# Product of adj ahead, reordered starts of the steps, and a threshold from the largest excluded candidate

**Profile.** One profiled execution on the slowest core, in us unless ns is written; L12 is line 12 of the kernel. 1 busy time (PEld: TensorE's weight loads), 2 busy tenths in 40 slices (PEclk: granted clock), 3 DMA queues, 4 the chain that ended last, 5 costly groups with the idle time before them and its releaser, 6 DMA issues.

```text
span 1933.3 us, 26058 instructions
## 1 busy us (share of the span) xinstructions
PE 1606.6 (83%) x8028; PEld 1189.3 (62%) x8028; DVE 1714.3 (89%) x4163; ACT 1375.9 (71%) x1551; POOL 1204.4 (62%) x2362
## 2 busy tenths in 40 slices
PE   5479999899999899998828939876997898899985
PEld 2156777676776676777306727654775676676765
DVE  6799999999999999994459989999999998999978
ACT  4587888788888688883277828765886787787841
POOL 0666666266666366661278847765887688788841
PEclk9689999899999999999868969988999899899998
DMA  5145555355554445556002202221222222222243
GB/s 187 44 175 175 183 173 169 122 181 177 171 174 170 161 166 175 176 188 232 6 1 91 94 1 93 94 87 35 85 85 82 93 88 93 64 90 83 81 138 97
DMA packets 67237, 231.06 MB, mean 120 GB/s; under 512 B 6672, under 2 KB 28368, under 8 KB 62160
## 3 DMA queue, kind: packets, MB, share of 16 engines
q1 hardware_dynamic: 61824, 161.50, 25.8%
q10 hardware_dynamic: 5200, 67.29, 9.4%
HBM read 216.45 MB, written 12.32 MB: 118 GB/s over the span
## 4 chain that ended last, share of the span: by engine, by line
DVE 55%; POOL 19%; issue 11%; PE 9%; ACT 5%; DVEq 1%; DMA 1%; POOLq 0%; ACTq 0%
DVE small L1070 11%; DVE below L1065 10%; DVE bufs L1026 8%; DVE bufs L1223 7%; POOL g L855 3%; DVE window L1088 3%; DVE small L1087 3%; PE ps_adj L474 2%; PE ps_turn L450 2%; POOL top_of L901 1%; PE ps_logits L415 1%; DVE bad_any L1053 1%; ACT unused L636 1%; POOL g L897 1%; ACT bufs L624 1%
## 5 line engine op out<-in xcount | busy, mean ns | idle before, releaser
L656 ACT ACTIVATE probs_t<-ps_turn 128x512 f32<-128x512 f32 x512 | 288.6, 597 | 318.6 <-PE ps_turn L450 305.4
L450 PE MATMUL ps_turn<-eye_sb,bufs 128*128 128x128 f32 x2048 | 325.6, 304 | 210.5 <-DVE bufs L1223 168.4
L461 PE MATMUL ps_att<-probs_t,xa 128*128 128x256 f32 x1920 | 429.9, 382 | 1.4 <-ACT probs_t L656 1.4
L450 PEld LDWEIGHTS ps_turn<-eye_sb,bufs 128*128 128x128 f32 x2048 | 239.3, 152 | 303.8 <-DVE bufs L1223 187.6
L461 PEld LDWEIGHTS ps_att<-probs_t,xa 128*128 128x128 f32 x1920 | 360.0, 190 | 90.9 <-issue 42.4
L1070 DVE MAX8 small<-below 128x8 f32<-128x256 f32 x1040 | 346.2, 410 | 2.2
L1065 DVE SCALAR_TENSOR_TENSOR below<-bufs,top_of 128x4096 f32<-128x4096 f32 x65 | 291.4, 4482 | 42.0 <-POOLq L902 32.5
L426 PE MATMUL ps_logits<-k_sb,q_sb 64*128 64x512 f32 x1024 | 265.6, 636 | 59.4 <-DVE bufs L1026 59.3
L1026 DVE TENSOR_SCALAR_CACHE_REDUCE bufs<-ps_logits 128x1024 f32<-128x1024 f32 x256 | 301.4, 1211 | 9.1 <-PE ps_logits L426 8.2
L1223 DVE SCALAR_TENSOR_TENSOR bufs<-bufs,tests 128x4096 f32<-128x4096 f32 x64 | 286.7, 4479 | 12.6 <-remote 5.9
L624 ACT ACTIVATE bufs<-bufs,neg_max 128x2048 f32<-128x2048 f32 x128 | 254.6, 1993 | 16.3 <-DVE neg_max L1032 16.3
(11 more groups left out here) (232 smaller groups left out, 2117.6 us busy)
## 6 DMA issues: line engine op xcount, KB each, us to landing
adj_buf<-adj_t SPq DMA_DIRECT2D x256, 512.0 KB, 4.5
xf<-adj ACTq DMA_DIRECT2D x32, 2048.0 KB, 8.0
z_sum<-z_pair SPq DMA_DIRECT2D x30, 128.0 KB, 1.8
xa<-x SPq DMA_DIRECT2D x8, 256.0 KB, 5.6
bufs<-x SPq DMA_DIRECT2D x1, 2048.0 KB, 18.3
x_shifted<-bufs SPq DMA_DIRECT2D x1, 2048.0 KB, 6.2
xa_next<-fin SPq DMA_DIRECT2D x16, 128.0 KB, 2.0
xf_next<-fin SPq DMA_DIRECT2D x16, 128.0 KB, 2.1
```

The source lines that it names most:

```text
L450: mm = pe.transpose(ps_turn[:, f % 2, j * P:(j + 1) * P], bufs[:, buf, blk * P:(blk + 1) * P], eye_sb[:])
L461: mm = pe.matmul(ps_att[:, 0:2 * P], xa[:, j, :], probs_t[:, j, :], start=(j == 0), stop=(j == NT - 1))
L656: act.activation(probs_t[:, 4 * f:4 * f + 4, par * P:(par + 1) * P], ps_turn[:, f % 2, :].rearrange("p (j i) -> p j i", i=P), ACT.Copy).th ...
```

**Timings so far.**

| | before |
|---|---|
| median of 3 runs | 1939.28 us (1938.28 to 1939.47) |
| profiled execution: time, span | 1935.1 us, 1933.3 us |
| busy: TensorE, VectorE, ScalarE, GpSimd | 83%, 89%, 71%, 62% |
| 120 to 500 us (step 0): busy TensorE, VectorE, GpSimd | 354.10, 363.94, 229.63 us |
| 1050 to 1450 us (step 1): busy TensorE, VectorE, GpSimd | 320.17, 375.49, 283.75 us |
| first guesses and tests of a window (L1065, L1100) | 65, 72 |
| the two bounds (L1072, L1073), mean of one | 195, 204 ns |

**Reference program.**

```python
h = relu(layernorm(x))                       # x: 4096 x 128
R = adj + eye; R = R / R.sum(-1, keepdims)   # adj: 4096 x 4096
for n in range(2):
    # top-p attention, p = 0.9
    q = Xa @ W1.T @ W2.T;  k = Xa @ W3.T
    probs = softmax(q @ k.T)                 # 4096 x 4096
    # sorted falling: keep an entry while the sum of those ahead of it is < 0.9
    A = probs * mask;  A = A / A.sum(-1)
    Xf = R @ Xf;  Xa = A @ Xa
    Z = Z + Xf @ U1[n].T + Xa @ U2[n].T
return x + layernorm(h + Z) * g + b
```

**Patch.**

- The window keeps the threshold as `next_below`, the largest candidate that is left out, and masks with `>`; before, it was `cut_test`, the smallest one kept, and `>=`. The test has three comparisons instead of four; `lack` and `least` come from one operation with `off_total`, which GpSimd computes for each tile.
- `adj_product` of pair p + 1 runs where that of pair p ran; that of pair 0 runs before the loop. `adj_out_t` has two buffers.
- At the start of a step, two chunks of logits of tile 0 come before the moments, tile 3 is taken before the first search, GpSimd's power of -0.5 becomes a root on ScalarE and a reciprocal on VectorE, and in step 1 the last guess of tile 0 comes before the first of tile 1.
- `x_shifted` lies in another buffer, and its addition runs at the end of `build_qk` of step 0.

```diff
@@ -89,7 +89,7 @@
         att_t = sb("att_t", [P, 2 * P])
-        adj_out_t = sb("adj_out_t", [P, 2 * P])
+        adj_out_t = sb("adj_out_t", [P, 2, 2 * P])
@@ -130,7 +130,7 @@
         z_last = bufs[:, 2, 0:BUFS * D].rearrange("p (t d) -> p t d", d=D)
-        x_shifted = bufs[:, 3, :].rearrange("p (t d) -> p t d", d=D)
+        x_shifted = probs_t[:, 8:24, :].rearrange("p a b -> p (a b)").rearrange("p (t d) -> p t d", d=D)
@@ -154,6 +154,8 @@
         minus_half = sb("minus_half", [P, 1])
+        dropped = sb("dropped", [P, 2])
+        off_total = sb("off_total", [P, BUFS, 2])
@@ -172,6 +174,9 @@
         var_ready = sem("var_ready")
+        spread_known = sem("spread_known")
+        sd_ready = sem("sd_ready")
+        inv_sd_ready = sem("inv_sd_ready")
@@ -251,7 +256,7 @@
         guess_order = ([(0, t, m) for t in range(NT) for m in range(GUESSES[0])] +
-                       [(1, 0, 0), (1, 0, 1), (1, 1, 0), (1, 0, 2), (1, 1, 1)] +
+                       [(1, 0, 0), (1, 0, 1), (1, 0, 2), (1, 1, 0), (1, 1, 1)] +
@@ -305,14 +310,17 @@
                 if step == 0:
+                    sp.dma_start(x_shifted, x).then_inc(x_reloaded, 16)
                     load_adj(0, 0, range(AB))
-                    sp.dma_start(x_shifted, x).then_inc(x_reloaded, 16)
...
                     sp.dma_start(xs_dram, x_shifted).then_inc(x_saved, 16)
+                load_adj(step, 0, range(AB, AC))
+                load_adj(step, 1, range(AB))
                 for p in range(PAIRS):
-                    load_adj(step, p, range(AB, AC))
-                    if p < PAIRS - 1:
-                        load_adj(step, p + 1, range(AB))
+                    if p + 1 < PAIRS:
+                        load_adj(step, p + 1, range(AB, AC))
+                    if p + 2 < PAIRS:
+                        load_adj(step, p + 2, range(AB))
@@ -343,7 +351,7 @@
             pe.wait_ge(loaded_w, 16 * 5)
-            pe.wait_ge(consts, 4)
+            pe.wait_ge(consts, 6)
@@ -486,7 +494,7 @@
                 width = 2 * D if step == 0 else D
-                for b, (src, ready) in enumerate(((att_t, att_copied), (adj_out_t, adj_copied))):
+                for b, (src, ready) in enumerate(((att_t[:], att_copied), (adj_out_t[:, p % 2, :], adj_copied))):
@@ -497,10 +505,12 @@
                 gram_of_keys(step)
+                pe.wait_ge(q_copied, NB * (step + 1))
+                pe.wait_ge(k_copied, NB * (step + 1))
+                logits_of(step, 0, range(0, 2))
                 moments_of(step)
-                pe.wait_ge(k_copied, NB * (step + 1))
-                for t in range(2):
-                    logits_of(step, t)
+                logits_of(step, 0, range(2, NC))
+                logits_of(step, 1)
@@ -508,31 +518,31 @@
                     pe.wait_ge(xf_last_loaded, 16)
+                logits_of(step, 3)
+                adj_product(step, 0, range(AC))
...
                     p, odd = t // 2, t % 2
-                    ahead = t + 3 < NT
+                    ahead = t > 0 and t + 3 < NT
+                    more = odd and p + 1 < PAIRS
...
                         logits_of(step, t + 3, range(0, 2))
-                    if odd:
-                        adj_product(step, p, range(0, AC // 2))
-                    elif p > 0:
+                    if more:
+                        adj_product(step, p + 1, range(0, AC // 2))
+                    elif not odd and p > 0:
...
                         logits_of(step, t + 3, range(2, NC))
-                    if odd:
-                        adj_product(step, p, range(AC // 2, AC))
-                        if p > 0:
-                            finish(step, p - 1)
-                    elif p > 0:
+                    if more:
+                        adj_product(step, p + 1, range(AC // 2, AC))
+                    if odd and p > 0:
+                        finish(step, p - 1)
+                    elif not odd and p > 0:
                         att_product(step, p - 1, range(NT // 2, NT))
-                adj_product(step, PAIRS - 1, range(0, 2))
                 turn(step, NT - 2)
-                adj_product(step, PAIRS - 1, range(2, 4))
                 finish(step, PAIRS - 2)
-                adj_product(step, PAIRS - 1, range(4, AC))
@@ -651,6 +661,8 @@
                 base, par = fill_of_turn(step, t), t % 2
+                if step == 0 and t == 0:
+                    act.wait_ge(x_saved, 16)
@@ -660,9 +672,9 @@
                 act.wait_ge(adj_done, n + 1)
-                if n > 0:
-                    act.wait_ge(turn_full, fill_of_finish(step, p - 1) + 2 if p > 0 else FILLS * step)
-                act.activation(adj_out_t[:], ps_adj[:, 0:2 * P], ACT.Copy).then_inc(adj_copied, 1)
+                if n > 1:
+                    act.wait_ge(turn_full, fill_of_finish(step, p - 2) + 2 if p > 1 else FILLS * step)
+                act.activation(adj_out_t[:, p % 2, :], ps_adj[:, 0:2 * P], ACT.Copy).then_inc(adj_copied, 1)
@@ -698,6 +710,8 @@
                 act.activation(moment[:], ps_turn[:, 0, 0:3 * NT], ACT.Copy).then_inc(moments_copied, 1)
+                act.wait_ge(spread_known, step + 1)
+                act.activation(model[:, 5, :], model[:, 1, :], ACT.Sqrt).then_inc(sd_ready, 1)
@@ -712,7 +726,7 @@
                     if not odd and p > 0:
-                        copy_adj(step, p - 1)
+                        copy_adj(step, p)
@@ -725,10 +739,11 @@
                         evaluate(step, t + 2)
+                    if t == 0:
+                        copy_adj(step, 0)
...
-                copy_adj(step, PAIRS - 1)
@@ -743,7 +758,9 @@
             pool.memset(minus_half[:], -0.5).then_inc(consts, 1)
-            pool.wait_ge(consts, 4)
+            pool.memset(dropped[:, 0:1], TOP_P - 1.0).then_inc(consts, 1)
+            pool.memset(dropped[:, 1:2], TOP_P - 1.0 - ROUND).then_inc(consts, 1)
+            pool.wait_ge(consts, 6)
@@ -791,8 +808,8 @@
                 link(pool.tensor_tensor(var, var, tmp, sub))
-                link(pool.tensor_scalar(var, var, 1e-6, None, high))
-                link(pool.tensor_tensor(inv_sd, var, minus_half[:].to_broadcast([P, NT]), ALU.pow))
+                pool.tensor_scalar(var, var, 1e-6, None, high).then_inc(spread_known, 1)
+                pool.wait_ge(inv_sd_ready, step + 1)
@@ -829,6 +846,7 @@
                 beside(pool.tensor_scalar(tenth, mass, 1.0 - TOP_P, None, mul))
+                beside(pool.tensor_scalar(off_total[:, par, :], dropped[:], mass, None, mul))
@@ -905,9 +923,10 @@
                 next_guess(step, 0)
+                if step == 1:
+                    last_guess(step, 0)
...
-                    last_guess(step, 0)
@@ -996,6 +1015,11 @@
                         norm_x(g + 2)
+                if step == 0:
+                    dve.wait_ge(loaded_ln, 16)
+                    dve.wait_ge(x_reloaded, 16)
+                    dve.tensor_tensor(x_shifted, x_shifted, shift.unsqueeze(1).to_broadcast([P, NT, D]), ALU.add)\
+                        .then_inc(x_moved, 1)
@@ -1012,6 +1036,11 @@
+            def invert_spread(step):
+
+                dve.wait_ge(sd_ready, step + 1)
+                dve.reciprocal(model[:, 2, :], model[:, 5, :]).then_inc(inv_sd_ready, 1)
+
@@ -1019,8 +1048,6 @@
                     dve.wait_ge(turn_full, fill_of_turn(last // NT, last % NT) + NB)
-                if c == 0 and n == BUFS - 1:
-                    dve.wait_ge(x_saved, 16)
@@ -1036,10 +1063,9 @@
                                                          ALU.is_ge, ALU.is_gt)
-            goal, low, high, mid, mass, up, gate, cut, tail, lack, over, spare = (s[:, i:i + 1] for i in range(12))
-            none, eighth, least, short = (tests[:, i:i + 1] for i in (0, 1, 2, 3))
-            cut_test, mass_test, most = (tests[:, i:i + 1] for i in (5, 8, 11))
-            left, right = tests[:, 0:4], tests[:, 2:12:3]
+            goal, low, high, mid, mass, up, gate, cut, tail, spare, over, empty = (s[:, i:i + 1] for i in range(12))
+            none, eighth, lack, least, next_below, mass_test = (tests[:, i:i + 1] for i in (0, 1, 2, 4, 6, 8))
+            left, right, lack_and_least = tests[:, 0:3], tests[:, 4:9:2], tests[:, 2:5:2]
@@ -1061,16 +1087,14 @@
-                total, top = mass_of[:, par:par + 1], top_of[:, par:par + 1]
+                top = top_of[:, par:par + 1]
                 link(dve.scalar_tensor_tensor(out=below[:], in0=e, scalar=top, in1=e, op0=is_le, op1=mul, accum_out=tail))
-                link(dve.tensor_scalar(lack, total, TOP_P - 1.0, tail, mul, add))
+                chain[0] += 1
+                dve.tensor_scalar(lack_and_least, off_total[:, par, :], tail, None, add).then_inc(dve_seq, 1)
...
                     dve.max(small[:, 8 * i:8 * i + 8], below[:, i * width:(i + 1) * width]).then_inc(dve_seq, 1)
-                chain[0] += 2
-                dve.tensor_scalar(least, total, -ROUND, lack, mul, add).then_inc(dve_seq, 1)
```

(41 more changed lines are left out.)

**Predicted.** VectorE's row search was taken to set the pace in both steps, though not alone (55% of the last chain, GpSimd 19%). Gains of 16 + 5 + 8 + 6 + 8 + 2 = 45 us, less about 6, gave 1900 us, 1880 to 1920.

**After the run.** Run time stayed within half a per cent, down by 0.17%.

The changed kernel took 1935.16 us, median of 11 runs (1931.21 to 1937.11), beside 1938.28 us (1936.92 to 1939.47) for the kernel before on the same chip. The ratio is 0.9983, 95% interval 0.9975 to 0.9990: 0.17% faster. Its profiled execution took 1936.8 us with a span of 1935.0 us, so the two traces, which differ by +1.7 us in span, show the same balance of gains and losses and not the small net gain.

A forecast was written before the change was run, and what follows sets the result against it.

The forecast's parts named there:

- 45 us of gains: Whole kernel: sum of the six forecast gains, 16 + 5 + 8 + 6 + 8 + 2 us, before the loss for a failing tile.
- to the first mask of step 0: Start of step 0: x shift no longer holds GpSimd, the 7.64 us wait shrinks, tile 3's take fills it; 8 us gained.
- first to last mask of step 0: Searches of step 0: four small VectorE operations fewer a search, 19 us, of which busy TensorE lets through perhaps 16.
- last mask of step 0 to first keys of step 1: End of step 0: the adj product moved ahead takes TensorE work from where VectorE idles; 8 us gained.
- first keys to second search of step 1: Start of step 1: the 22.85 us wait shrinks, but tile 1's guess becomes the wait; 2 us gained.
- second search to last mask of step 1: Searches of step 1: shorter on VectorE, but GpSimd gets one more small operation a tile; 5 us gained.
- last mask to end: End of step 1: the adj product moved ahead leaves TensorE less to do there; 6 us gained.
- more failing tiles: Searches: one tile more fails the stricter test against the excluded candidate; about 6 us lost.
- 5 of VectorE's 19 us: Step 1 searches: part of the saving on VectorE counted as arriving, since GpSimd gets one more small operation a tile.
- 0.6 us each: Each tile's search on VectorE: estimated saving, gaps included, from about four small operations fewer; 19 us in step 0.

The follow-up runs named there:

- The threshold change alone: Kernel before with only the largest excluded candidate as threshold, three tests and off_total on GpSimd, order of work as before: 1930.30 us, ratio 0.9964.

**Why the prediction was wrong.**

I forecast 1900 us, 1880 to 1920; the kernel took 1935.16 us against 1938.28 us. The main cause is that in the second step VectorE's search and GpSimd's guesses for it last nearly as long as each other. The change made the search shorter, but the guesses longer and the second guess of the step later, so that now much of the step runs at the pace of the guesses. Two runs show it. With only the order of two guesses at the start of step 1 put back as it was, the changed kernel took 1925.91 us, 10.7 us less than the kernel before on the same chip. With only the new small operation (`off_total`) taken off GpSimd, it took 1925.45 us, 10.3 us less. The change as it stands was 3.1 us below the kernel before, so each of the two costs about 7 us. The 95% intervals of the two ratios (0.9927 to 0.9961 and 0.9930 to 0.9963) lie clear of that of the change (0.9975 to 0.9990); no run took out both. A third loss is read from the traces alone: the operations that grade a tile which fails its first test got longer, 8.8 us in all.

Of the 46.7 us between the 45 us of gains that I added up and the 1.7 us by which the profiled span grew, 19.9 us lie in the second step from its first keys on, 17.5 us in the first step up to its last mask, and 9.4 us in the two ends of the steps. Term by term, from the two traces (us; minus is faster; the measured terms add up to the 1.7 us, rounding aside):

| stretch | forecast | measured |
|---|---|---|
| to the first mask of step 0 | -8 | -1.8 |
| first to last mask of step 0 | -16 | -4.7 |
| last mask of step 0 to first keys of step 1 | -8 | -4.3 |
| first keys to second search of step 1 | -2 | +6.6 |
| second search to last mask of step 1 | -5 | +6.3 |
| last mask to end | -6 | -0.3 |
| more failing tiles | +6 | 0, no tile more failed |

**Step 1, the steady part.** I had seen that GpSimd works back to back there and gets one more operation, and still let 5 of VectorE's 19 us through. The step that failed is that I gave that operation no price of its own on the engine that sets the pace, and the longer work on a failing tile no price at all. The timelines of GpSimd, before and after, at one tile of step 1:

```profile
1426.50 0.21 POOL L831 TENSOR_SCALAR g<-mass_of 128x1 f32<-128x1 f32 x1
1426.79 0.57 POOL L832 TENSOR_TENSOR expo<-mass_of,root 128x1 f32<-128x1 f32 x1
```

```profile
1427.60 0.22 POOL L848 TENSOR_SCALAR g<-mass_of 128x1 f32<-128x1 f32 x1
1427.91 0.30 POOL L849 TENSOR_SCALAR off_total<-dropped,mass_of 128x2 f32<-128x2 f32 x1
1428.17 0.57 POOL L850 TENSOR_TENSOR expo<-mass_of,root 128x1 f32<-128x1 f32 x1
```

From one operation to the one that both kernels have it was 0.29 us and is 0.57 us. That is 9 us in a step, and with the operation out the stretch from the second search to the last mask fell by 8.1 us. VectorE's work did get shorter, but it waits: behind the second search of the step 31.2 us for guesses instead of 9.3 us. The waits grew by 21.9 us and the stretch by 6.3 us, so VectorE's other time in it fell by 15.6 us, and none of that arrived. The threshold change alone gave 12.4 us in 29 tiles of step 0 and took 6.3 us in step 1.

Two kinds of tile share this stretch. From mask to mask, behind the second one, the 25 tiles that pass their first test became 1.3 us shorter in all, where 0.6 us each would be 15 us; with the new operation off GpSimd they became 7.7 us shorter. The five that fail became 5.6 us longer, and 4.3 us longer with that operation off. For them the changed kernel makes the threshold anew and has more operations to grade the result. VectorE's timeline at the fifth tile of step 1, before and after, from the first of these operations to the one behind the last:

```profile
1143.21 0.16 DVE L1105 TENSOR_REDUCE share<-flags 128x1 f32<-128x3 f32 x1
...
1145.04 0.21 DVE L1049 STREAM_TRANSPOSE bad_t<-bad 128x32 f32<-128x32 f32 x1
```

```profile
1139.68 0.15 DVE L1129 TENSOR_REDUCE share<-flags 128x1 f32<-128x2 f32 x1
...
1142.61 0.21 DVE L1075 STREAM_TRANSPOSE bad_t<-bad 128x32 f32<-128x32 f32 x1
```

That is 2.93 us for 1.83 us, eight times in both kernels, six of them in step 1. Six times 1.10 us, less the 0.6 us that each of the five tiles saves, is 3.6 us (an estimate); no run took these operations out alone.

A further limit is in both kernels: GpSimd's operations that fall on VectorE's two long passes take 4.4 us instead of 0.2 to 0.4 us. Before the change, in GpSimd's timeline:

```profile
1433.07 4.43 POOL L897 TENSOR_SCALAR g<-g 128x1 f32<-128x1 f32 x1
...
1439.38 4.43 POOL L855 TENSOR_SCALAR g<-raw,g,point 128x1 f32<-128x1 f32 x1 [0.35 <-POOL top_of L901]
```

The first began within VectorE's mask pass (1432.85 us), the second just behind the start of the next search (1439.12 us). In step 1, behind the second search, 58 of the 62 passes held a GpSimd operation in this way before the change and 59 of 62 behind it. So GpSimd's period holds both passes in nearly every tile, and a shorter chain of small operations on VectorE gives GpSimd nothing. The Trainium skill, page "SBUF — State Buffer", section "SBUF: two separate sides", says that VectorE and GpSimd share a pair of ports as an exclusive lock, which the one that starts first holds for the whole instruction; a VectorE operation with two inputs in SBUF takes part in it against a GpSimd operation that reads SBUF. The trace agrees: both passes read two inputs of 128x4096 and stall GpSimd by about their own length (4.43 us for passes of 4.48 us), while the 16 MAX8 operations of 5.3 us between them, with one input, leave its operations at 0.2 to 0.6 us.

**Step 1, the start.** I forecast a gain of 2 us, with the guess of tile 1 as the next wait. The wait was the right one, its size was not: making the last guess of tile 0 first took away the overlap between ScalarE's counts for one tile and GpSimd's work for the other, and 36.2 us passed between the two guesses instead of 25.3 us with the old order. (ScalarE counts a tile's entries against points that GpSimd names, and GpSimd makes the guess from the counts.) The start won 15.4 us at the first search, and 11.1 us of them were gone at the second.

**Step 0, the steady part.** The mechanism held and the size was near: 11.7 us from the mask of tile 0 to that of tile 29, 0.40 us a tile where the chain of small operations alone is 0.6 us shorter, since in some tiles a wait in front of the last maximum, named "issue", took up to 2.03 us, and the two tiles that fail became 0.2 and 0.3 us longer. What I did not see are the last two tiles, where the searches are shorter because no logits are taken: VectorE waited 3.85 us there for guesses (1.76 us before) and 6.46 us in front of the last mask (1.00 us before). That brought the gain down to 4.7 us.

**The product of adj with Xf moved ahead.** I forecast 8 us at the end of step 0 and 6 us at the end of step 1, as TensorE has 12 us less to do there. TensorE's backlog did go. In the timeline of TensorE before and after, the first turn of the last tile of step 0:

```profile
898.54 1.04 PE L450 MATMUL ps_turn<-eye_sb,bufs 128*128 128x128 f32 x8
```

```profile
885.70 1.97 PE L458 MATMUL ps_turn<-eye_sb,bufs 128*128 128x128 f32 x8 [11.09 <-DVE bufs L1254]
```

It now waits for the mask, as hoped, instead of starting 6.4 us behind it (the mask pass ended at 892.1 us before, at 885.6 us after). But the idle time brought the granted clock down; the windows view of the changed kernel, with the clock as the third number from the end:

```profile
874.00:886.00 12.00, 0.91 (x8) 0.72 (x7) 5.36 (x9) 0.00 (x0) 0.00 (x0) 0.65 0.92 354
886.00:890.00 4.00, 4.00 (x19) 3.77 (x18) 0.28 (x3) 1.19 (x2) 0.00 (x0) 0.50 0.02 8
```

At 0.50, which is 1.2 GHz, the eight turns took 1.97 us for 1.04 us, and from the first turn to the start of the second of the two closing products of the step it was 15.2 us for 12.8 us (900.87 and 911.36 us). So 4.3 us were won where I counted 8. At the end of step 1 nothing was won. VectorE's timeline there, after the change: the last mask, then the first and the last operation of the normalization of 28 tiles.

```profile
1892.68 4.49 DVE L1254 SCALAR_TENSOR_TENSOR bufs<-bufs,tests 128x4096 f32<-128x4096 f32 x1 [3.95 <-remote]
...
1897.62 3.89 DVE L1295 TENSOR_REDUCE stat<-bufs 128x28 f32<-128x3584 f32 x1
...
1921.98 3.89 DVE L1306 TENSOR_TENSOR q_sb<-q_sb,bufs 128x3584 f32<-128x3584 f32 x1
```

Behind the last mask VectorE works through to the end, 42.3 us for 42.6 us before. TensorE's last products start at about 1911 us in both. My term of 6 us rested on TensorE ending the kernel, and its last rows say otherwise.

**Step 0, the start.** I forecast 8 us here. VectorE's addition to x, which held a GpSimd operation for 4.62 us, no longer stands in the way, and GpSimd's power of 5.46 us is gone, but two chunks of logits now stand ahead of the moments. ScalarE's copy of them starts at 56.34 us for 50.84 us, so the first guess comes 1.0 us later. That is the miss of this term: I left out what the early logits push back. The mask of tile 0 came 1.8 us earlier, as VectorE no longer takes logits ahead of it, and that with a new wait of 3.60 us in front of it.

The step that weighs most is thus the one for step 1 as a whole: I forecast 7 us of gain from the keys on, and 12.9 us of loss came. The next is the steady part of step 0 with its last two tiles, 11.3 us short.

**What to carry to other kernels.**

Where two engines run a loop against each other, work out both periods before pricing a saving: here 0.6 us off VectorE's tile, together with 0.28 us put on GpSimd's, brought 1.3 us of 15 us in the 25 tiles that pass at once, and the 0.28 us alone was worth 8 us in the step. Price the rare path too: a shorter test that leaves more to do for a failing tile cost 1.10 us each time. An order at the start of a loop is judged by the second item, not the first: bringing one guess forward by 2.5 us delayed the next by 8.4 us, and the kernel by about 7 us. And look at what stands between the last event and the end on every engine before counting a shorter tail.

**What the runs showed that was not expected.**

- GpSimd's power over 128x32 took 5.46 us, over 128x1 0.57 us. The root on ScalarE and the reciprocal on VectorE cost it a wait of 2.99 us in its place.
- In front of the mask pass of some tiles for which no logits are taken, VectorE waited for something that the profile calls "remote": 3.60, 6.46 and 3.95 us in the changed kernel (100.75, 881.15 and 1892.68 us), 5.88 us once in the kernel before; in the others the wait was 1.0 us. The wait stands behind the conditional blocks. The Trainium skill, page "Runtime: NRT & Kernel Launch", section "Instruction fetch mechanics", says that a taken branch beyond the prefetched instructions has to fetch them first, which would fit; no run here tried it, and the cause stays open.
